# The layer-0 and layer-1 softmax division with one matmul for the reciprocal row, and a full fence behind the experts

## Chip, cores and metric

One Trainium2 chip, all 8 cores. Each core computes one of 8 batch entries with the same program. The metric is the device time in microseconds of the slowest core.

## The reference, cut to what matters

```
x = L0_attn_x                                   # (8, 2048, 1024)
xn = layernorm(x)                               # layer 0
q = xn @ Wq + bq;  k = xn @ Wk + bk;  v = k     # 16 heads of 64
attn = softmax(q k^T * 1024**-0.5);  att0 = attn v
moe0 = sum over the top 2 of 8 experts of w_e * relu(xn @ W1[e]) @ W2[e]
x = x + att0 + moe0
xn = layernorm(x)                               # layer 1
q, k, v with 16 query heads and 4 key/value heads, rotary q and k
att1 = softmax(causal(q k^T / 8)) v @ Wo
ffn1 = xn @ (alpha * ternary(weight))^T + bias
x = x + att1 + ffn1
```

## The kernel before, in words

x is held transposed in SBUF, as 8 chunks of 128 features by 2048 tokens, in fp32 (`xTs`), and the normalized copy in bf16 (`xnTs`). The stages follow one another: layer norm, attention of layer 0, the experts, layer norm, attention of layer 1, the ternary layer together with the output projection. Each engine has one queue, written out in the order of the calls of `pb.op`; class `PB` works out waits from the names that each operation reads and writes. `fence` takes a snapshot of the counters of all semaphores, and the first write of any name after it waits for that snapshot; a wait that an engine has already made is not repeated (`on`). The fence behind the experts (L785) leaves out the four counters of the weight conversion: `gp` (GpSimd's own operations), `pga` and `pgb` (its loads) and `ppw` (its stores). That conversion runs on GpSimd through the attention of layer 0 and the experts: it loads fp32 expert weights, casts them to bf16 (L699, L716) and stores them to DRAM, from where SP's queue loads them for the expert matmuls (L747, L768). All conversions are put into GpSimd's queue before the experts' loop.

Attention works on a pair of heads (`h12` 0 and 1) and a tile of 512 queries (`tau`, 4 of them), for 8 pairs per layer, in steps of 128 keys (`attn_stream_gen`): 16 steps for every tile of layer 0; 4, 8, 12 and 16 in layer 1, which is causal. A step has two score matmuls (L338) into PSUM banks 0 and 1, or 2 and 3 in odd steps, one exp over both on ScalarE (L360), in layer 1's last four steps of a tile a mask multiply per head on VectorE (L371), and two value matmuls (L350) of the step before, which accumulate in bank 4 and bank 5. The stationary side of these has 65 columns: 64 of the head and one of ones, so row 64 of the bank is the sum of the exps, by which the tile has to be divided.

The division of a tile is called a fin, one for each head. Both stand in the queues behind the second step's score matmuls of the next tile and ahead of that tile's first value matmul, which writes the same banks 4 and 5 (`flush`, called at `kc == 1`; the last tile's comes at the end of the pair). A fin is: Ln and Exp with scale -1 on ScalarE (L442 and L445, in layer 1 L1057 and L1060), which gives the reciprocal as a row of 512 in fp32; on VectorE a cast to bf16, `hi` (L448, L1063), and the subtraction row minus `hi`, `lo` (L450, L1065); on TensorE two matmuls of a row of ones with `hi` and with `lo` (L452 and L456, L1067 and L1071), which copy the row to 128 partitions and add the two parts in PSUM; on VectorE the copy to SBUF (L460, L1075) and the multiply of the head's 64 rows (L467, L1077), in layer 0 with an add into x (L471). The copy waits for the matmul that names the bank as written; before, that is the `lo` one. In layer 0 the projections of the next pair (`prologue_chunks`: L493, L514, and `norms` with L535) are woven in, one chunk for three steps of the stream. In layer 1 each pair begins with its own weights' cast (L1001), query projection (L1008) and norms.

Of the kernel before, what the change touches and what calls it, by code (L numbers as in the profile page):

```python
# [11 lines left out]
ALU = mybir.AluOpType  # L12
# [20 lines left out]
class PB:  # L33
# [19 lines left out]
    def fence(self, exempt=(), skip_sems=()):  # L53
        snap = [(s, self.cnt[s]) for s in self.cnt if s not in skip_sems]
        self.last_fence = snap
        self.fence_exempt = set(exempt)
        if hasattr(self, "ready"):
            for k, st in self.ready.items():
                if k not in exempt:
                    st["fence"] = snap  # L60
# [90 lines left out]
def build_nc(stages=ALL_STAGES, dbg=None):  # L151
# [29 lines left out]
    with ExitStack() as ctx:  # L181
        pb = PB(nc, ctx)
# [11 lines left out]
        onesb = sb("onesb", [1, NT], BF16)  # L194
# [8 lines left out]
        bank = [bankA[:, i * NT:(i + 1) * NT] for i in range(4)] + \  # L203
# [6 lines left out]
        for dc in range(DCH):  # L210
# [10 lines left out]
                            writes=["onescol"])  # L221
# [163 lines left out]
        def emit_attn0(xn_done):  # L385
# [11 lines left out]
            rrow = lsb("rrow0", [1, 2 * NT], F32)  # L397
# [18 lines left out]
                   reads=["bqbf"])  # L416
# [18 lines left out]
            def mk_fin(h12, tgt_fn):  # L435
                def fin():
# [13 lines left out]
                    pb.op("vector", lambda e: e.tensor_tensor(lo, rr, hi, ALU.subtract),  # L450
                          reads=[f"rrow{h12}", f"rhi{h12}"], writes=[f"rlo{h12}"])
                    pb.op("tensor", lambda e: e.matmul(  # L452
                        bank[bb][:, :], onesb[0:1, 0:128], hi, start=True, stop=False),
                        reads=[f"rhi{h12}", "onesb"],
                        wait=pb._dep_waits((), [f"b{bb}"]))
                    pb.op("tensor", lambda e: e.matmul(  # L456
                        bank[bb][:, :], onesb[0:1, 0:128], lo, start=False, stop=True),
                        reads=[f"rlo{h12}", "onesb"], writes=[f"b{bb}"])
# [148 lines left out]
        def emit_moe0(xn_done):  # L607
# [177 lines left out]
            pb.fence(skip_sems=("gp", "pga", "pgb", "ppw"))  # L785

        def emit_attn1(xn_done):
# [209 lines left out]
            for hp in range(DCH):  # L997
# [52 lines left out]
                def mk_fin1(h12, ytgt, ybase, t0):  # L1050
                    def fin():
# [13 lines left out]
                        pb.op("vector", lambda e: e.tensor_tensor(lo, rr, hi, ALU.subtract),  # L1065
                              reads=[f"rrow{h12}", f"rhi{h12}"], writes=[f"rlo{h12}"])
                        pb.op("tensor", lambda e: e.matmul(  # L1067
                            bank[bb][:, :], onesb[0:1, 0:128], hi, start=True, stop=False),
                            reads=[f"rhi{h12}", "onesb"],
                            wait=pb._dep_waits((), [f"b{bb}"]))  # L1070
                        pb.op("tensor", lambda e: e.matmul(  # L1071
                            bank[bb][:, :], onesb[0:1, 0:128], lo, start=False, stop=True),
                            reads=[f"rlo{h12}", "onesb"], writes=[f"b{bb}"])
# [283 lines left out]
```

How the kernel before makes its waits and increments, by code:

```python
            def body(eng):  # L131
                for w, fn, incs in ops:
                    for s, c in w:
                        eng.wait_ge(sems[s], c)
                    ins = fn(eng)
                    for s, n in incs:
                        ins.then_inc(sems[s], n)
```

## Time and profile before

| | us |
|---|---|
| median of two runs | 7008.85 (6994.83 to 7022.87) |
| profiled execution | 7003.67 |
| its span, slowest core | 7002.1 (the others 6975.4 to 6999.3) |
| mean granted TensorE clock of each core | 0.877 to 0.879 |

The profile shows one execution on the slowest core. PE is TensorE's matmuls, PEld its weight loads, DVE VectorE, ACT ScalarE, POOL GpSimd; a line number is that of the kernel before. Behind an operation, "idle before <-releaser" says how long its engine stood still ahead of it, and whose end let it go. The granted clock is a share of 2.4 GHz. A busy share is a mean over stages that differ; what a change in one stage is worth is read from that stage.

### The profile page before, as it was taken

The page shows a single profiled execution, that of the slowest core. Times are in us where ns is not written, and L with a number is a line of the kernel's source. Part 1 is how long each engine was busy: PE and PEld are TensorE (multiplying, and loading weights), DVE is VectorE, ACT ScalarE, POOL GpSimd, SP SyncE. Part 2 cuts the span into 40 slices and gives each one's busy share as a digit, 9 for nine tenths or more (in the row PEclk, how much of TensorE's full clock was granted, in tenths as well). Part 3 has the DMA queues.
Part 4 walks back from the last instruction along what each step waited for, and adds up shares of the span by engine and source line. Part 5 has one row for each costly group of instructions (what it writes and reads, how often), then busy time and mean ns, then how long its engine had stood idle before and what let it go on. Part 6 is the DMA issues. An engine that isn't in the chain of part 4 may idle for free.

```text
span 7002.1 us, 83439 instructions; the slowest of 8 cores (6975.4 to 7002.1 us)
## 1 busy us (share of the span) xinstructions
PE 5351.8 (76%) x23303; PEld 2147.3 (31%) x23303; DVE 1439.3 (21%) x2660; ACT 1924.9 (27%) x2813; POOL 1060.5 (15%) x1169
## 2 busy tenths in 40 slices
PE   3566666646999989999999999999999435555536
PEld 0222222213444334444434444444444011111102
DVE  5222222222011010100101010101011633333336
ACT  0355555541211111111111212121111024545530
POOL 0233333332222222222222200000000000000000
PEclk9887787768999999999999999999999566767768
DMA  1534434346777777776777743444444000000011
GB/s 61 166 109 128 132 121 139 110 162 186 230 242 220 215 238 225 229 255 218 220 255 212 221 147 145 149 149 149 151 151 151 6 22 3 4 6 4 4 53 68
DMA packets 205108, 989.73 MB, mean 141 GB/s; under 512 B 23014, under 2 KB 33518, under 8 KB 137082
## 3 DMA queue, kind: packets, MB, share of 16 engines
q1 hardware_dynamic: 92922, 573.29, 24.0%
q0 software_dynamic: 111744, 411.09, 19.7%
q8 instruction: 210, 3.44, 0.2%
q14 instruction: 232, 1.90, 0.1%
HBM read 841.69 MB, written 142.61 MB: 141 GB/s over the span
## 4 chain that ended last, share of the span: by engine, by line
PE 59%; DMA 12%; ACT 11%; DVE 11%; issue 6%; DVEq 0%; ACTq 0%; SPq 0%; POOL 0%; POOLq 0%
PE bankA L747 22%; PE bankA L768 22%; ACT exp L360 7%; DMA w2buf<-sw 5%; DMA w1buf<-sw 5%; PE bankB L350 4%; PE bankA L338 2%; PE bank L493 2%; ACT rtmpB L919 1%; PE bankA L1124 1%; PE bankA L1225 1%; DVE rhl L450 1%; DVE rb L460 1%; DVE rb L1075 1%; DVE xnTs L292 1%
## 5 line engine op out<-in xcount | busy, mean ns | idle before, releaser
L768 PE MATMUL bankA<-hid,w2buf 128*128 128x512 bf16 x8192 | 1801.5, 382 | 102.0 <-DMA w2buf<-sw 73.0
L747 PE MATMUL bankA<-xnTs,w1buf 128*128 128x512 bf16 x8192 | 1806.4, 382 | 69.5 <-DMA w1buf<-sw 69.1
L755 ACT ACTIVATE hid<-bankA 128x512 bf16<-128x512 f32 x1024 | 611.3, 597 | 3148.1 <-PE bankA L747 3148.1
L768 PEld LDWEIGHTS bankA<-hid,w2buf 128*128 128x128 bf16 x8192 | 799.3, 98 | 1104.2 <-issue 171.1
L747 PEld LDWEIGHTS bankA<-xnTs,w1buf 128*128 128x128 bf16 x8192 | 799.8, 98 | 1085.4 <-issue 156.4
L360 ACT ACTIVATE exp<-bankA,colpool 128x1024 bf16<-128x1024 f32 x832 | 907.7, 1113 | 492.7 <-PE bankA L338 460.3
L776 DVE TENSOR_TENSOR mtmp<-bankA,cbs 128x512 f32<-128x512 f32 x256 | 177.1, 692 | 3403.3 <-PE bankA L768 3403.3
L716 POOL CAST castb<-stg 128x1024 bf16<-128x1024 f32 x256 | 269.2, 1051 | 1466.3 <-DMA stg<-l0w 1466.3
L699 POOL CAST castb<-stg 128x2048 bf16<-128x2048 f32 x128 | 245.3, 1917 | 1041.0 <-DMA stg<-l0w 1041.0
L110 POOL DMA_DIRECT2D stg<-l0w x384 | 332.2, 865 | 221.6 <-DVE wkbf L310 203.5
L350 PE MATMUL bankB<-exp,vG 128*65 128x512 bf16 x640 | 259.5, 469 | 131.8 <-DVE exp L371 75.4
L110 POOL DMA_DIRECT2D sw<-castb x384 | 210.2, 547 | 211.1 <-POOL castb L716 140.7
L815 POOL IOTA invfr<- 1x128 f32 x1 | 0.2, 241 | 1580.8 <-DVE c L818 1580.8
L448 DVE CAST rhl<-rrow 1x512 bf16<-1x512 f32 x64 | 34.4, 537 | 869.0 <-ACT rrow L445 869.0
L110 POOL DMA_DIRECT2D outT<-xTs x8 | 4.2, 537 | 1364.3 <-DVE xTs L1135 1364.3
L780 DVE TENSOR_TENSOR xTs<-xTs,mtmp 128x512 f32<-128x512 f32 x256 | 184.3, 720 | 27.3 <-DVE mtmp L776 0.9
L452 PE MATMUL bankA<-rhl,onesb 1*128 1x512 bf16 x64 | 33.4, 523 | 187.8 <-DVE rhl L448 187.8
L371 DVE TENSOR_TENSOR exp<-exp,cmaskS 128x512 bf16<-128x512 bf16 x256 | 97.3, 422 | 338.2 <-ACT exp L360 338.2
L350 PE MATMUL bankB<-exp,vA0b 128*65 128x512 bf16 x256 | 108.7, 425 | 61.7 <-ACT exp L360 56.0
L350 PE MATMUL bankB<-exp,vA0a 128*65 128x512 bf16 x256 | 107.5, 420 | 60.8 <-ACT exp L360 55.0
L1067 PE MATMUL bank<-rhl,onesb 1*128 1x512 bf16 x64 | 36.1, 564 | 152.5 <-DVE rhl L1063 152.5
L338 PE MATMUL bankA<-qT,kT 64*128 64x512 bf16 x640 | 150.7, 468 | 0.1
(218 smaller groups left out, 3242.2 us busy)
## 6 DMA issues: line engine op xcount, KB each, us to landing
w1buf<-sw SPq DMA_DIRECT2D x256, 1024.0 KB, 6.8
w2buf<-sw SPq DMA_DIRECT2D x256, 1024.0 KB, 6.8
stg<-l0w POOLq DMA_DIRECT2D x128, 1024.0 KB, 7.6
stg<-l0w POOLq DMA_DIRECT2D x256, 512.0 KB, 5.8
sw<-castb POOLq DMA_DIRECT2D x128, 512.0 KB, 3.7
sw<-castb POOLq DMA_DIRECT2D x256, 256.0 KB, 3.6
xTs<-xT SPq DMA_DIRECT2D x8, 1024.0 KB, 16.8
wtf<-l1wt SPq DMA_DIRECT2D x16, 512.0 KB
```

What stands on the lines that cost most here:

```text
L110: self.on(qeng, lambda e, o=out, i=in_: e.dma_start(o, i), wait=w, inc=[(sem, 16)])
L338: lambda e, kc=kc, h12=h12, q4=q4, t=t: e.matmul(bank[q4][:, :], t["klhsT"](kc, h12), t["qrhs"][h12], start=True, stop=True),
L350: lambda e, kp=kp, h12=h12, q4=q4, t=t, nkc=nkc: e.matmul(bank[4 + h12][0:65, :], t["vap"](kp, h12), t["expb"][:, q4 * NT:(q4 + 1) * NT], ...
L360: lambda e, pp=pp, t=t: e.activation(t["expb"][:, pp * NT:(pp + 2) * NT], bankA[:, pp * NT:(pp + 2) * NT], AF.Exp, bias=t["negcol"]),
L493: e.matmul(bnk[:, :], wbf[:, dc * 1024 + hp * 128: dc * 1024 + (hp + 1) * 128], xnch(dc)[:, t0:t0 + NT], start=(dc == 0), stop=False),
L699: pb.op("gpsimd", lambda e, slot=slot: e.tensor_copy(castb[:, 0:2048], stg[:, slot * 2048:(slot + 1) * 2048]), reads=[f"stg{slot}"], write ...
L716: pb.op("gpsimd", lambda e, slot=slot: e.tensor_copy(castb[:, 0:1024], stg[:, slot * 2048:slot * 2048 + 1024]), reads=[f"stg{slot}"], writ ...
L747: e.matmul(bnk[:, :], w1buf[:, slot * 4096 + dc * NT + fp * 128: slot * 4096 + dc * NT + (fp + 1) * 128], xnch(dc)[:, t0:t0 + NT], start=( ...
L755: pb.op("scalar", lambda e, f=f, bnk=bnk: e.activation(hid[:, f * NT:(f + 1) * NT], bnk[:, :], AF.Relu), reads=[bkkey], writes=[f"hid{f % ...
L768: e.matmul(bnk[:, :], w2buf[:, slot * 4096 + fc * 128:slot * 4096 + (fc + 1) * 128], hid[:, fc * NT:(fc + 1) * NT], start=(fc == 0), stop= ...
L776: pb.op("vector", lambda e, bnk=bnk, mslot=mslot: e.tensor_tensor(mtmp[:, mslot * NT:(mslot + 1) * NT], bnk[:, :], cbs[:], ALU.mult), read ...
L780: pb.op("vector", lambda e, dc=dc, t0=t0, mslot=mslot: e.tensor_tensor(xch(dc)[:, t0:t0 + NT], xch(dc)[:, t0:t0 + NT], mtmp[:, mslot * NT: ...
```

## The change

In both fins the subtraction that makes `lo` and the matmul with `lo` go away. The `hi` matmul starts and ends the accumulation, and now names the bank as written, so the copy waits for it. The reciprocal that is multiplied with is then one rounded to bf16. `fence` loses its argument `skip_sems`, and the fence behind the experts covers all counters.

```diff
--- before.py
+++ after.py
@@ -50,8 +50,8 @@
         self.cnt[name] += n
         return self.cnt[name]
 
-    def fence(self, exempt=(), skip_sems=()):
-        snap = [(s, self.cnt[s]) for s in self.cnt if s not in skip_sems]
+    def fence(self, exempt=()):
+        snap = [(s, self.cnt[s]) for s in self.cnt]
         self.last_fence = snap
         self.fence_exempt = set(exempt)
         if hasattr(self, "ready"):
@@ -447,15 +447,10 @@
                         reads=[f"rrow{h12}"], writes=[f"rrow{h12}"])
                     pb.op("vector", lambda e: e.tensor_copy(hi, rr),
                           reads=[f"rrow{h12}"], writes=[f"rhi{h12}"])
-                    pb.op("vector", lambda e: e.tensor_tensor(lo, rr, hi, ALU.subtract),
-                          reads=[f"rrow{h12}", f"rhi{h12}"], writes=[f"rlo{h12}"])
                     pb.op("tensor", lambda e: e.matmul(
-                        bank[bb][:, :], onesb[0:1, 0:128], hi, start=True, stop=False),
-                        reads=[f"rhi{h12}", "onesb"],
+                        bank[bb][:, :], onesb[0:1, 0:128], hi, start=True, stop=True),
+                        reads=[f"rhi{h12}", "onesb"], writes=[f"b{bb}"],
                         wait=pb._dep_waits((), [f"b{bb}"]))
-                    pb.op("tensor", lambda e: e.matmul(
-                        bank[bb][:, :], onesb[0:1, 0:128], lo, start=False, stop=True),
-                        reads=[f"rlo{h12}", "onesb"], writes=[f"b{bb}"])
                     rbs = rb2[:, h12 * NT:(h12 + 1) * NT]
                     pb.op("vector", lambda e: e.tensor_copy(rbs, bank[bb][:, :]),
                           reads=[f"b{bb}"], writes=[f"rb{h12}"])
@@ -782,7 +777,7 @@
                             mtmp[:, mslot * NT:(mslot + 1) * NT], ALU.add),
                             reads=[f"mtmp{mslot}", f"x{dc}"], writes=[f"x{dc}"])
             lctx.close()
-            pb.fence(skip_sems=("gp", "pga", "pgb", "ppw"))
+            pb.fence()
 
         def emit_attn1(xn_done):
             yctx = ExitStack()
@@ -1062,15 +1057,10 @@
                             reads=[f"rrow{h12}"], writes=[f"rrow{h12}"])
                         pb.op("vector", lambda e: e.tensor_copy(hi, rr),
                               reads=[f"rrow{h12}"], writes=[f"rhi{h12}"])
-                        pb.op("vector", lambda e: e.tensor_tensor(lo, rr, hi, ALU.subtract),
-                              reads=[f"rrow{h12}", f"rhi{h12}"], writes=[f"rlo{h12}"])
                         pb.op("tensor", lambda e: e.matmul(
-                            bank[bb][:, :], onesb[0:1, 0:128], hi, start=True, stop=False),
-                            reads=[f"rhi{h12}", "onesb"],
+                            bank[bb][:, :], onesb[0:1, 0:128], hi, start=True, stop=True),
+                            reads=[f"rhi{h12}", "onesb"], writes=[f"b{bb}"],
                             wait=pb._dep_waits((), [f"b{bb}"]))
-                        pb.op("tensor", lambda e: e.matmul(
-                            bank[bb][:, :], onesb[0:1, 0:128], lo, start=False, stop=True),
-                            reads=[f"rlo{h12}", "onesb"], writes=[f"b{bb}"])
                         rbs = rb2[:, h12 * NT:(h12 + 1) * NT]
                         pb.op("vector", lambda e: e.tensor_copy(rbs, bank[bb][:, :]),
                               reads=[f"b{bb}"], writes=[f"rb{h12}"])
```

## Rows read from the trace of the kernel before

**Rows 1.** The page: busy time, granted clock in 40 slices, chain by engine.
```profile
PE 5351.8 (76%) x23303; PEld 2147.3 (31%) x23303; DVE 1439.3 (21%) x2660; ACT 1924.9 (27%) x2813; POOL 1060.5 (15%) x1169
PEclk9887787768999999999999999999999566767768
PE 59%; DMA 12%; ACT 11%; DVE 11%; issue 6%; DVEq 0%; ACTq 0%; SPq 0%; POOL 0%; POOLq 0%
```

**Rows 2.** By stretch: length, busy PE, PEld, DVE, ACT, POOL, clock, DMA share, GB/s.
```profile
290.00:1541.00 1251.00, 797.08 (x3635) 263.83 (x3633) 280.42 (x425) 676.71 (x912) 416.84 (x450) 0.79 0.41 128
5790.00:6768.00 978.00, 542.95 (x1670) 138.26 (x1670) 325.60 (x666) 509.09 (x602) 0.00 (x0) 0.70 0.01 4
```

**Rows 3.** Timeline, one flush of layer 1: start us, us, engine, line, [idle <-releaser].
```profile
6053.21 0.41 DVE L1063 CAST rhl<-rrow 1x512 bf16<-1x512 f32 x1 [4.20 <-ACT rrow L1060]
6053.68 0.63 ACT L1060 ACTIVATE rrow<-rrow 1x512 f32<-1x512 f32 x1
6053.73 0.68 DVE L1065 TENSOR_TENSOR rhl<-rrow,rhl 1x512 bf16<-1x512 f32 x1
...
6053.77 0.58 PE L1067 MATMUL bank<-rhl,onesb 1*128 1x512 bf16 x1 [2.94 <-DVE rhl L1063]
...
6054.55 0.58 PE L1071 MATMUL bank<-rhl,onesb 1*128 1x512 bf16 x1 [0.21 <-DVE rhl L1065]
6055.24 0.69 DVE L1075 COPY rb<-bank 128x512 f32<-128x512 f32 x1 [0.83 <-PE bank L1071]
...
6056.64 0.40 DVE L1063 CAST rhl<-rrow 1x512 bf16<-1x512 f32 x1
...
6057.98 0.58 PE L1071 MATMUL bank<-rhl,onesb 1*128 1x512 bf16 x1 [0.20 <-DVE rhl L1065]
...
6060.29 0.61 PE L350 MATMUL bankB<-exp,vG 128*65 128x512 bf16 x1 [1.17 <-DVE yT L1077]
...
6061.59 1.11 ACT L360 ACTIVATE exp<-bankA,colpool 128x1024 bf16<-128x1024 f32 x1 [6.14 <-PE bankA L338]
```

**Rows 4.** Groups by line, both subtractions: count | busy us, mean ns | idle.
```profile
L450 DVE TENSOR_TENSOR rhl<-rrow,rhl 1x512 bf16<-1x512 f32 x64 | 48.7, 761 | 7.4 <-DVE rhl L448 0.9
...
L1065 DVE TENSOR_TENSOR rhl<-rrow,rhl 1x512 bf16<-1x512 f32 x64 | 43.6, 681 | 6.6
```

**Rows 5.** Waits: engine, line and tile, releaser: us in total, times, longest.
```profile
DVE rb L1075 <- PE bank L1071: 53.1, 64, 1.2
DVE rb L460 <- PE bankA L456: 50.7, 63, 1.2
...
PE bank L1008 <- DVE wq1bf L1001: 24.3, 8, 7.6
```

**Rows 6.** Waits in 1700 to 3500 us; from the timeline, GpSimd's next work.
```profile
PE bankA L768 <- DMA w2buf<-sw: 58.5, 38, 7.1
PE bankA L747 <- DMA w1buf<-sw: 53.4, 37, 5.7
...
5575.15 0.24 POOL L815 IOTA invfr<- 1x128 f32 x1 [1580.84 <-DVE c L818]
```

**Rows 7.** Table by stretch (columns as rows 2), then TensorE's timeline.
```profile
1469.00:1480.00 11.00, 3.01 (x7) 0.53 (x5) 6.05 (x10) 4.55 (x6) 3.19 (x3) 0.58 0.49 154
1485.00:1499.00 14.00, 10.34 (x46) 2.64 (x44) 0.00 (x0) 12.18 (x12) 5.25 (x6) 1.00 0.44 152
...
1449.62 0.61 PE L338 MATMUL bankA<-qT0b,kT0b 64*128 64x512 bf16 x2
1451.15 0.61 PE L338 MATMUL bankA<-qT0b,kT0b 64*128 64x512 bf16 x2
...
1486.24 0.39 PE L338 MATMUL bankA<-qT0b,kT0b 64*128 64x512 bf16 x2
...
1488.62 0.39 PE L338 MATMUL bankA<-qT0b,kT0b 64*128 64x512 bf16 x2
...
1531.52 0.37 PE L452 MATMUL bankA<-rhl,onesb 1*128 1x512 bf16 x1 [1.96 <-DVE rhl L448]
```

## Prediction

> **What bounds the kernel now.** I read the page first: TensorE is busy for 5351.8 us of 7002.1 and the chain that ended last runs through TensorE for 59%, but also 11% through ScalarE and 11% through VectorE [rows 1]. The strip of the granted clock says where: in the dense middle (the experts of layer 0) it is at 9 or more tenths, in the two attention stages it is lower. The table by stretch puts numbers to that: the attention of layer 0 with its projections (290 to 1541 us) has TensorE busy for 797 of 1251 us at a mean clock of 0.79, the attention of layer 1 (5790 to 6768 us) 543 of 978 us at 0.70 [rows 2]. So there no engine is full; waits between engines set the time. I went into the timeline to find them. Where one query tile ends and the next begins, both heads of the pair are divided by their sums: one flush, two "fins". The rows of one flush of layer 1 [rows 3] are a strictly serial ladder: ScalarE's Exp, the cast to the high half (DVE L1063), the subtraction that makes the low half (DVE L1065), two matmuls (L1067 high, L1071 low), the copy out of PSUM (L1075), the multiply (L1077), then the same for the other head, and only then the next value matmul (L350 at 6060.29). TensorE executes in order and stands in the flush; ScalarE has no exp to do from 6055.44 to 6061.59, since no new scores come. Nothing covers the ladder.
>
> **The subtraction and the low matmul.** They are removed 128 times: 4 query tiles x 8 head pairs x 2 heads in each layer; the groups of the two subtraction lines have 64 members each [rows 4]. I take one rung of the ladder from starts in [rows 3]. Before: high cast at 6053.21, subtraction at 6053.73, low matmul at 6054.55, copy at 6055.24: cast to copy 2.03 us. The high matmul starts at 6053.77, that is 0.56 us after the cast, and it overlaps the subtraction; only the low one releases the copy. Afterwards the high matmul has the flag that the copy waits for. It is as long as the low one (0.58 us both), so the copy follows it by the same 6055.24 - 6054.55 = 0.69 us. After: 0.56 + 0.69 = 1.25 us. Saved: 2.03 - 1.25 = 0.78 us; by the starts of the two matmuls, 6054.55 - 6053.77, it is the same 0.78. It is not 0.68 + 0.58 (the two removed durations), since the high matmul already ran under the subtraction.
>
> Does the second head save as much? Its cast (6056.64) waits in VectorE's queue for the first head's multiply, so it moves up by 0.78; its own inputs are ready, ScalarE's second Exp having begun at 6053.68 and taken 0.63 us, done at 6054.31. The moved cast would start at 6055.86, 1.5 us later than that. The second rung is as long as the first (cast at 6056.64 to low matmul at 6057.98, 1.34 us, as 6053.21 to 6054.55), so it gives 0.78 again, and the last value matmul, L350 at 6060.29, is released by the second multiply. So a flush is shorter by 2 x 0.78 = 1.56 us, and 64 flushes by 99.8 us.
>
> Layer 0 has the same rungs with an add after each multiply, so there is still more slack before the second cast. There GpSimd's casts of the expert weights run beside VectorE, and VectorE's instructions that touch SBUF alone are stretched now and then. The subtraction has a share of that: its mean is 761 ns in layer 0 against 681 in layer 1 [rows 4]. Those 0.08 us go with it, 64 x 0.08 = 5.1 us. The bounds are nothing (the stretch is met by the next instruction instead) and 5.1; I take the full 5.1.
>
> **Is every flush on the path?** The copy waits for the low matmul in 63 of 64 cases in layer 0, and in all 64 in layer 1, 0.8 us each [rows 5]: no fin finds VectorE occupied by something else. Eight flushes of layer 1 are not followed by scores but by the next pair's query projection; it waits for VectorE's cast of the weights (L1001), which is queued behind the last multiply, 24.3 us in 8 times [rows 5]. That moves up too. In layer 0 the last flush of a pair stands before the next pair's value projection and the norms; TensorE stands in it in the same way, and the norms queue behind the add on VectorE. The loads on SP's queue that follow layer 0's attention wait for the fence at its end, which names the last matmul and the last add, so they move with it.
>
> **The fence after the experts.** It now also lists the four counters of the weight conversion. GpSimd, which does that work, stands idle for 1580.84 us before 5575.15, thus since 3994.3 [rows 6], while the experts, whose end the fence marks, need all of the converted weights before they can end; each of these waits is met when it is reached. The queues behind them are VectorE's first layer-norm cast, TensorE's and ScalarE's first work of that stage, each with at most four waits that find the counter long there; the next fence asked for the same counters anyway, and a wait already made is not repeated. The cost is nothing, at most about 1 us.
>
> **Given back.** Layer 0's attention ends 49.9 + 5.1 = 55 us sooner, while the conversion of the weights on GpSimd and its DMA keep their pace. Another 55 us of expert work then lies beside that traffic. In 1700 to 3500 us TensorE waits 58.5 + 53.4 = 111.9 us for weights, 6.2% [rows 6]. 55 x 0.062 = 3.4 us come back. The bounds are 0 and that sum doubled.
>
> **The sum.** 7003.7 (this execution; its span is 7002.1) - 99.8 - 5.1 + 3.4 = 6902.2 us. The median of the two runs shown is 7008.85, 5 us above the profiled execution, and they span 28 us; I leave the forecast at 6902.2, which is 1.5% below the median. 2% is about what a measurement of this kernel can tell from no change, and the saving falls short of it.
>
> **The clock, which the sum leaves alone.** In the stretch of a flush (1469 to 1480 us) the granted clock is 0.58 on average, and it is 1.00 from 1485 on; in between TensorE resumes at the low level [rows 7]. At 1.2 GHz one key step of the stream is 1.53 us (score matmuls at 1449.62 and 1451.15), at 2.4 GHz two steps are 2.38 us (1486.24 and 1488.62), 1.19 each [rows 7]. So the some three slow steps after a flush (5 us from 1480 to 1485) cost 3 x 0.34 = 1.0 us. The change touches this on both sides: the standstill is shorter by 1.56 us, and it has two matmuls of 0.58 us fewer in it. The standstill is some 11 us (1469 to 1480) in this flush, and over 9 remain, so I expect the clock to fall in it as before, and to come back after as many steps. An error of one step per flush either way is 64 x 0.34 = 22 us; I widen the range by that. The Trainium skill (TensorE: Matmul & The Clock Gate, What's actually happening) says that the slow clock is the default and that activity releases it; by that rule the removed matmuls are not pure waste. The 0.58 in the flush agrees with it. What it would do here is worked out in the clock rivals below.
>
> **Rivals.** (a) The clock comes back later: with less work in the flush, another three slow steps follow. 64 x 1.0 = 64 us of the 101 are lost: 6966. For it: layer 1 has TensorE little busy and a mean of 0.70 already. Against: the removed matmuls lie in the standstill, and not in the dense stretch ahead of the recovery. Chance 7%. (b) The clock hardly comes back at all, and this ends slower. There are 8 x 4 x 16 + 8 x (4 + 8 + 12 + 16) = 832 key steps and some 3 x 64 = 192 are slow now; if the other 640 were slow, 640 x 0.34 = 218 us: 7120. It passes the kernel of before once 4.7 more steps per flush (1.6 / 0.34) are slow. Against it: TensorE is back at 1.00 behind this flush [rows 7]. 2%. (c) The clock is kept through the shorter flush: 1.0 us and twice 0.2 us for the remaining high matmuls (0.58 in [rows 3], 0.37 at 1531.52 in [rows 7]), 64 x 1.4 = 90 us more: 6812. For it: the matmul at 1531.52 took 0.37, so the clock holds for a while. Against: over 9 us of standstill remain. 4%. (d) Only one head of two saves, because the second is held by something that I don't see: 50 us, 6952. The 1.5 us of slack speak against it. 5%. That the change does nothing here is excluded by the 127 waits for the low matmul.
>
> **Chances.** Sum as forecast, with one clock step either way: 82%, its own range 6870 to 6930. (a) 7, (b) 2, (c) 4, (d) 5. A range of 6865 to 6955 takes in (d) and leaves out (a), (b), (c) and the tails of the forecast (some 4), 17 in 100. Faster by over 2% means under 6868.7: (c) and a tail of the forecast, 0.08. Slower by over 2% (7149) needs more than (b): 0.01. Within 2%: 0.91.
>
> **What would show it.** In the profile after: cast to copy 1.25 us in L1063 and L1075's places, no second matmul; the copies wait some 0.8 us for the high matmul; stage lengths 1251 less 55, 978 less 50, the experts longer by 3; nothing new in the waits at the start of the second layer-norm; granted clock within 0.02 of 0.79 and 0.70. Wrong would be: flushes shorter by 0.8 instead of 1.6 (d), or flushes as forecast and key steps of 1.53 us in greater or smaller number (a to c).

## The result, and the profile after

| | before | changed |
|---|---|---|
| median of all executions, us | 7180.69 (10) | 6957.34 (11) |
| lowest to highest, us | 6990.8 to 7674.6 | 6904.6 to 7539.29 |
| ratio of the executions compared | 1 | 0.9869, 95% interval 0.9821 to 0.9917 |
| profiled execution and its span, us | 7003.67, 7002.1 | 6900.59, 6899.0 |

Both medians contain executions in which some cores ran at a lower TensorE clock (five of the changed kernel's, 7266 to 7539 us); the ratio and every number below are from the others ("the executions" from here on). The change makes the kernel 1.3% faster, less than the 2% that the prediction took as the least it could tell from no change, and that sign and size were forecast (1.5%). The forecast of 6902.2 lies within 2 us of the profiled execution, which is luck: that execution is the fastest of the 15 of the changed kernel told of below. The range, 6865 to 6955, was missed: the median is 2.3 us above its upper end. What was wrong is therefore the level and its spread, and the experiments have to say whether the mechanism was right on its own account.

The page of the changed kernel, as [rows 1]: busy time, granted clock in 40 slices, chain by engine.

```profile
PE 5271.8 (76%) x23175; PEld 2134.0 (31%) x23175; DVE 1364.6 (20%) x2532; ACT 1925.1 (28%) x2813; POOL 1061.6 (15%) x1169
PEclk9888787778999999999999999999999666776768
PE 61%; DMA 12%; ACT 11%; DVE 9%; issue 6%; DVEq 0%; ACTq 0%; SPq 0%; POOL 0%; POOLq 0%
```

TensorE and VectorE each have 128 instructions fewer, the 128 matmuls and the 128 subtractions. VectorE's share of the chain went from 11 to 9%, TensorE's from 59 to 61%. The strip keeps its shape: dense middle, lower clock in the attention stages at either side.

One flush of layer 1 on the timeline (start, duration, engine, line of the changed kernel, in brackets the idle time and who ended it). L1058 is the high cast, L1060 the high matmul, L1065 the copy, L1067 the multiply, L338 the scores:

```profile
6035.84 0.41 DVE L1058 CAST rhl<-rrow 1x512 bf16<-1x512 f32 x1 [3.66 <-ACT rrow L1055]
6036.31 0.63 ACT L1055 ACTIVATE rrow<-rrow 1x512 f32<-1x512 f32 x1
6036.40 0.58 PE L1060 MATMUL bank<-rhl,onesb 1*128 1x512 bf16 x1 [2.96 <-DVE rhl L1058]
...
6037.09 0.69 DVE L1065 COPY rb<-bank 128x512 f32<-128x512 f32 x1 [0.83 <-PE bank L1060]
6037.88 0.68 DVE L1067 TENSOR_TENSOR yT<-bankB,rb 64x512 bf16<-64x512 f32 x1
6038.49 0.40 DVE L1058 CAST rhl<-rrow 1x512 bf16<-1x512 f32 x1
6039.04 0.58 PE L1060 MATMUL bank<-rhl,onesb 1*128 1x512 bf16 x1 [2.06 <-DVE rhl L1058]
...
6041.35 0.61 PE L350 MATMUL bankB<-exp,vG 128*65 128x512 bf16 x1 [1.17 <-DVE yT L1067]
6041.89 0.10 PEld L338 LDWEIGHTS bankA<-qT,kT 64*128 64x128 bf16 x2 [0.43 <-issue]
...
6043.43 0.61 PE L338 MATMUL bankA<-qT,kT 64*128 64x512 bf16 x2
...
6044.96 0.61 PE L338 MATMUL bankA<-qT,kT 64*128 64x512 bf16 x2
...
6046.05 0.10 PEld L338 LDWEIGHTS bankA<-qT,kT 64*128 64x128 bf16 x2 [0.41 <-issue]
```

Against [rows 3]: cast at 6035.84, copy at 6037.09, so 1.25 us from cast to copy where it was 2.03. The second cast to the last value matmul (L350, 6041.35) is 2.86 us, before 6060.29 - 6056.64 = 3.65. The whole from first cast to last value matmul is 5.51 us, before 7.08: 1.57 us shorter. The steps behind it still run at the low level (score matmuls 1.54, 1.53 us apart) until the third, 1.09, which is where the clock is back at 2.4 GHz. Over all flushes it is the same: of 1024 score matmuls of layer 0 and 640 of layer 1, 132 and 242 took longer than 0.5 us before (medians of the 8 cores), and 140 and 238 do after.

Waits (in total, times, longest) and groups of VectorE by line (count, busy, mean ns), to set beside [rows 5] and [rows 4]:

```profile
DVE rb L1065 <- PE bank L1060: 52.6, 64, 0.8
DVE rb L455 <- PE bankA L450: 50.2, 63, 1.2
...
L448 DVE CAST rhl<-rrow 1x512 bf16<-1x512 f32 x64 | 38.1, 596 | 873.2 <-ACT rrow L445 873.2
L1058 DVE CAST rhl<-rrow 1x512 bf16<-1x512 f32 x64 | 26.4, 412 | 107.6 <-ACT rrow L1055 107.1
```

The copies wait 0.8 us each for the one matmul that is left, as many times as before. The high casts of layer 0 (L448) have a mean of 596 ns on this core, those of layer 1 412.

The stages, each from the first start of one line to the last start of another, as the median of the 8 cores (lowest and highest core), in us:

| stage | before | changed, first profile | changed, second profile |
|---|---|---|---|
| attention of layer 0: first projection to last add | 1370.8 (1365 to 1386) | 1316.3 (1312 to 1325) | 1311.9 (1304 to 1319) |
| experts: to their last add | 3887.7 (3872 to 3904) | 3876.4 (3864 to 3907) | 3886.2 (3880 to 3912) |
| layer norm, angles, keys and values of layer 1 | 313.7 | 312.7 | 312.6 |
| attention of layer 1: first query projection to last multiply | 1010.8 (1010.5 to 1012) | 958.2 (957 to 960) | 959.4 (957 to 960) |
| ternary layer and output projection | 207.8 | 207.4 | 207.5 |

The time left both attention stages, by 54.5 and 52.6 us. The experts' stage differs by more from core to core (43 us), and from one profile to the next (10 us), than the 3.4 us by which it was expected to grow.

### The profile page after: what moved, and what is told of

It reads as the page before. It is cut to its first block, busy times and chain, and to the rows that moved or that the text cites. A ratio compares the mean times of both kernels' runs of the same rounds, so it can differ in the third digit from the quotient of the medians.

```text
span 6899.0 us, 82752 instructions; the slowest of 8 cores (6848.3 to 6899.0 us)
## 1 busy us (share of the span) xinstructions
PE 5271.8 (76%) x23175; PEld 2134.0 (31%) x23175; DVE 1364.6 (20%) x2532; ACT 1925.1 (28%) x2813; POOL 1061.6 (15%) x1169
## 4 chain that ended last, share of the span: by engine, by line
PE 61%; DMA 12%; ACT 11%; DVE 9%; issue 6%; DVEq 0%; ACTq 0%; SPq 0%; POOL 0%; POOLq 0%
PE bankA L742 22%; PE bankA L763 22%; ACT exp L360 7%; DMA w2buf<-sw 5%; DMA w1buf<-sw 5%; PE bankB L350 5%; PE bankA L338 2%; PE bank L488 2%; ACT rtmpB L914 1%; PE bankA L1114 1%; PE bankA L1215 1%; DVE rb L455 1%; DVE rb L1065 1%; DVE xnTs L292 1%; DVE t1s L289 1%
## 5 line engine op out<-in xcount | busy, mean ns | idle before, releaser
L350 PE MATMUL bankB<-exp,vG 128*65 128x512 bf16 x640 | 256.1, 464 | 132.7 <-DVE exp L371 75.8
L448 DVE CAST rhl<-rrow 1x512 bf16<-1x512 f32 x64 | 38.1, 596 | 873.2 <-ACT rrow L445 873.2
L350 PE MATMUL bankB<-exp,vA0b 128*65 128x512 bf16 x256 | 109.2, 427 | 62.5 <-ACT exp L360 57.6
L350 PE MATMUL bankB<-exp,vA0a 128*65 128x512 bf16 x256 | 108.4, 423 | 60.4 <-ACT exp L360 55.1
L1060 PE MATMUL bank<-rhl,onesb 1*128 1x512 bf16 x64 | 36.5, 570 | 152.7 <-DVE rhl L1058 152.7
L338 PE MATMUL bankA<-qT,kT 64*128 64x512 bf16 x640 | 149.0, 464 | 0.0
```

Source lines behind the costliest of these rows:

```text
L338: lambda e, kc=kc, h12=h12, q4=q4, t=t: e.matmul(bank[q4][:, :], t["klhsT"](kc, h12), t["qrhs"][h12], start=True, stop=True),
L350: lambda e, kp=kp, h12=h12, q4=q4, t=t, nkc=nkc: e.matmul(bank[4 + h12][0:65, :], t["vap"](kp, h12), t["expb"][:, q4 * NT:(q4 + 1) * NT], ...
```

## Experiments

**Each layer alone.** The edit is the diff's for one of the two fins; the fence stays as before.

```diff
-pb.op("vector", lambda e: e.tensor_tensor(lo, rr, hi, ALU.subtract), ...)
-pb.op("tensor", lambda e: e.matmul(bank[bb][:, :], onesb[0:1, 0:128], lo, start=False, stop=True), ...)
```

> The subtraction and the low matmul are gone in the fins of layer 0 alone. Ladder theory: layer 0's attention, from the first projection to the last add (1371 us in the kernel before, 1320 in the changed one, medians of 8 cores), takes 1320 us, layer 1's attention (first query projection to last multiply, 1011 before, 958 after) stays at 1011. Total about 51 us under the kernel before, ratio 0.993. Rival, the two layers' savings lean on each other or on the fence: layer 0 is not at 1320, or layer 1 moves too.

Measured: ratio 0.9915 (0.9854 to 0.9975). The attention of layer 0 took 1316.5 and 1319.5 us on the two cores of the profiled execution that can be compared, layer 1's 1011.0 and 1011.7.

> The subtraction and the low matmul are gone in the fins of layer 1 alone. Ladder theory: layer 1's attention 958 us, layer 0's 1371 us, total about 52 us under the kernel before, ratio 0.9925. If part of layer 0's gain of the changed kernel is lost again in the experts, this kernel is as good as or better than the one with layer 0 alone by the sum of the stages; if not, the same within 5 us.

Measured: ratio 0.9898 (0.9798 to 0.9998), from two executions, which is too wide to settle whether it is 2% and to tell this kernel from the last. The stages say more: layer 1's attention 957.9 us, layer 0's 1373.8, the experts 3895.3. So the two layers' savings stand each in its own stage, and neither needs the other.

**The fence alone.**

```diff
-pb.fence(skip_sems=("gp", "pga", "pgb", "ppw"))
+pb.fence()
```

> Only the fence behind the experts takes the four counters in. Theory: nothing, the stretch from the last add of the experts to layer 1's first query projection is 313.7 us (before) within 1 us, total ratio 1.000. Rival, the fence costs: that stretch grows by more than 1 us. The stage is 312.8 us in the changed kernel, 0.9 us shorter than before; if the fence makes that, this kernel has it too.

Measured: ratio 0.9997 (0.9968 to 1.0026), the stretch behind the experts 313.2 us, 0.5 under the kernel before's. The fence costs nothing that can be seen, as forecast; the 1.0 us by which that stretch differs between the kernels is not settled by this and is of the size of its scatter (312.7 to 313.9 by core). The experts' stage took 3901.5 us here and 3895.3 in the last kernel, though nothing ahead of it differs from the kernel before, where it took 3887.7: these 8 and 14 us are scatter, and a measure of what this stage can show.

**Only the subtraction gone.** The low matmul stays and adds a row of zeros, so it has nothing to wait for.

```diff
-pb.op("vector", lambda e: e.tensor_tensor(lo, rr, hi, ALU.subtract), ...)
+pb.op("vector", lambda e: e.memset(rhl[:], 0.0), ...)   # once per layer
```

> Of the pair only the subtraction goes; the low matmul stays and adds a row of zeros, set once, so the reciprocal is the rounded one as in the changed kernel. Ladder theory: the low matmul now starts right behind the high one, by the 0.43 us that one 512-column matmul takes at 1.2 GHz (back-to-back score matmuls in this trace), so the copy comes 0.78 - 0.43 = 0.35 us earlier than before at the low clock, 0.78 - 0.22 = 0.56 at the full one: 128 x 0.35 to 0.56 = 45 to 72 us, layer 1's attention 985 to 988 us, layer 0's 1343 to 1348. Rival, the gain is the subtraction's own time (0.68 to 0.76 us on VectorE): the stages come out like the changed kernel's less 0.1 us per fin, 965 and 1330. Rival, the gain is the matmul's: the stages stay at 1011 and 1371.

Measured: ratio 0.9881 (0.9837 to 0.9925); layer 1's attention 986.8 us, layer 0's 1339.3. One second fin of layer 1 on its timeline (L1065 cast, L1067 high, L1071 zero row, L1075 copy, L1077 multiply, in this kernel's lines):

```profile
6036.80 0.41 DVE L1065 CAST rhl<-rrow 1x512 bf16<-1x512 f32 x1
6037.35 0.58 PE L1067 MATMUL bank<-rhl,onesb 1*128 1x512 bf16 x1 [2.41 <-DVE rhl L1065]
6037.73 0.63 PE L1071 MATMUL bank<-rhl,onesb 1*128 1x512 bf16 x1
6038.47 0.69 DVE L1075 COPY rb<-bank 128x512 f32<-128x512 f32 x1 [1.26 <-PE bank L1071]
6039.26 0.68 DVE L1077 TENSOR_TENSOR yT<-bankB,rb 64x512 bf16<-64x512 f32 x1
```

The zero row starts 0.38 us behind the high one and the copy 1.67 us behind the cast: 2.03 before, 1.25 without either. So 24.0 of layer 1's 52.6 us go with the wait for the subtraction and 28.6 with the matmul. Neither rival holds: the saving of one rung isn't an instruction's duration, it is the distance on the path. Layer 0 came out 4 us better than the bracket.

**The rest of the flush: clock.** The added matmuls write the bank that the high matmul then overwrites, and are read by nobody.

```diff
+for _ in range((8, 10)[h12]):    # layer 1: (10, 8), with kT1 in the place of wkbf
+    pb.op("tensor", lambda e: e.matmul(bank[bb][:, :], wkbf[:, 0:128], xnch(0)[:, 0:NT], start=True, stop=True), ...)
 pb.op("tensor", lambda e: e.matmul(bank[bb][:, :], onesb[0:1, 0:128], hi, start=True, stop=True), ...)
```

> The changed kernel with matmuls that nobody reads ahead of each high matmul (8 and 10 in layer 0, 10 and 8 in layer 1; 128x512, into the same bank, which the high matmul then overwrites), so that TensorE works through the flush. Clock theory: a flush's cost has a second part beside the ladder, the steps at 1.2 GHz behind it. If work in the flush keeps the clock at 2.4 GHz, 3 steps x 0.34 us and two high matmuls x 0.2 us are saved per flush: 64 x 1.4 = 90 us, layer 1's attention 913 us, layer 0's 1271 us, granted clock in both clearly over 0.81 and 0.73. Rival, the clock does not answer to such work, or the added matmuls at the low clock (0.43 us each, 18 of them 7.7 us) outlast the ladder: the stages come out at 958 and 1316 or longer by up to 64 x 3 us.

Measured: layer 1's attention 939.3 us, layer 0's 1287.8; one execution, 6893.5. By stretch (length; busy PE, PEld, DVE, ACT, POOL; granted clock, DMA share, GB/s), both attention stages of one core of the changed kernel:

```profile
167.40:1489.90 1322.50, 837.20 (x3920) 285.75 (x3920) 261.50 (x458) 710.07 (x976) 426.60 (x460) 0.81 0.43 131
5709.80:6666.60 956.80, 512.48 (x1648) 134.74 (x1648) 291.47 (x622) 521.22 (x625) 0.00 (x0) 0.73 0.02 4
```

and of the one with the filling:

```profile
166.70:1452.40 1285.70, 924.83 (x4496) 328.11 (x4496) 252.24 (x459) 708.62 (x976) 412.32 (x449) 0.90 0.42 131
5699.30:6633.90 934.60, 614.67 (x2224) 185.62 (x2224) 291.34 (x623) 518.72 (x625) 0.00 (x0) 0.84 0.02 5
```

The granted mean goes from 0.81 and 0.73 to 0.90 and 0.84, the score matmuls over 0.5 us from 140 and 238 to 84 and 190 (medians of the cores), and the stages shorten by 28.5 and 18.9 us. A flush on TensorE's timeline (L1066 are the added ones, L1070 the high matmuls):

```profile
6016.14 2.33 PE L1066 MATMUL bank<-xnTs,kT 128*128 128x512 bf16 x10
6019.18 0.37 PE L1070 MATMUL bank<-rhl,onesb 1*128 1x512 bf16 x1 [0.71 <-DVE rhl L1063]
6019.49 1.90 PE L1066 MATMUL bank<-xnTs,kT 128*128 128x512 bf16 x8
6021.61 0.37 PE L1070 MATMUL bank<-rhl,onesb 1*128 1x512 bf16 x1 [0.23 <-DVE rhl L1063]
...
6023.72 0.38 PE L350 MATMUL bankB<-exp,vG 128*65 128x512 bf16 x1 [1.40 <-DVE yT L1077]
...
6024.90 0.39 PE L338 MATMUL bankA<-qT,kT 64*128 64x512 bf16 x2
...
6026.35 0.39 PE L338 MATMUL bankA<-qT,kT 64*128 64x512 bf16 x2
```

Both high matmuls take 0.37 us and the steps behind are at 2.4 GHz here; behind other flushes of the same core some steps are still at 1.2 GHz. TensorE is idle for 1.40 us again before the last value matmul; whether that is the reason is not shown. Clock theory holds in kind, and its size is about half of what was expected: 47 of 90 us. The rival of no answer falls. For the whole kernel a gain is not shown: the one execution is 7 us under the fastest of the changed kernel, and its experts' stage took 3930.5 us, 44 to 54 more than there.

**The rest of the flush: VectorE's queue.**

```diff
-for h12 in range(2):
-    if pending_fin[h12]:
-        pending_fin[h12]()
+gens = [pending_fin[h12]() for h12 in range(2) if pending_fin[h12]]
+for _ in range(3):               # cast | matmul, copy, multiply | add
+    for g in gens:
+        next(g, None)
```

> The changed kernel with the two heads' fins interleaved: both casts, then high matmul, copy and multiply of each head, then in layer 0 both adds. Queue theory: the second head's cast waited in VectorE's queue behind the first head's copy, multiply and add, though its input was there. Layer 1: first cast at 0, second cast after the second Exp at 1.2, first copy at 1.7, then multiply, copy, multiply, 0.8 us apart: the last value matmul comes 0.6 us earlier than now, 32 x 0.6 = 19 us, stage 939 us. Layer 0: the add (0.79 us and its stretches) leaves the path as well, 32 x 1.4 = 45 us, stage 1271 us. Total 64 us under the changed kernel. Rival, TensorE or ScalarE sets the flush's length and not VectorE's queue: no stage moves by more than 5 us.

Measured: layer 1's attention 932.0 us, layer 0's 1267.2; three executions, 6864.0 to 6878.0 us. The flush of layer 1 (L1062 cast, L1065 high matmul, L1070 copy, L1072 multiply, L352 value matmul):

```profile
5903.16 0.41 DVE L1062 CAST rhl<-rrow 1x512 bf16<-1x512 f32 x1 [3.66 <-ACT rrow L1059]
...
5904.37 0.41 DVE L1062 CAST rhl<-rrow 1x512 bf16<-1x512 f32 x1 [0.79 <-ACT rrow L1059]
5904.71 0.67 DVE L1070 COPY rb<-bank 128x512 f32<-128x512 f32 x1
5904.93 0.58 PE L1065 MATMUL bank<-rhl,onesb 1*128 1x512 bf16 x1 [0.62 <-DVE rhl L1062]
5905.48 0.68 DVE L1072 TENSOR_TENSOR yT<-bankB,rb 64x512 bf16<-64x512 f32 x1
5906.20 0.69 DVE L1070 COPY rb<-bank 128x512 f32<-128x512 f32 x1
...
5907.00 0.69 DVE L1072 TENSOR_TENSOR yT<-bankB,rb 64x512 bf16<-64x512 f32 x1
5907.83 0.61 PE L352 MATMUL bankB<-exp,vG 128*65 128x512 bf16 x1 [0.91 <-DVE yT L1072]
```

The second cast sits at 5904.37, in the gap in which the first copy waits, and the four instructions behind it run 0.7 to 0.8 us apart: 4.67 us from the first cast to the last value matmul, 5.51 in the changed kernel. That is 0.84 us, 27 us in 32 flushes, and the stage moved by 26.2. The queue theory holds and was sized too small (0.6 us): the first copy starts 1.55 us behind the first cast, where 1.7 was expected, and the three steps behind it are 2.29 us together and not 2.4.

Both together, with 8 and 4 added matmuls in layer 0, 10 and 4 in layer 1:

> Both of the last two at once, with 8 and 4 (layer 0) and 10 and 4 (layer 1) unread matmuls. If the two effects are separate, the stages drop by the sum of theirs: by both forecasts layer 1's attention 894 us, layer 0's 1226 us. If the shorter flush already keeps the clock, the filling adds less here than on its own; if the filling outlasts the shorter ladder, it costs.

Measured: 1255.6 and 917.9 us, where the sum of both forecasts was 1226 and 894; two executions of 6834.4 and 6839.4. The filling is worth 11.6 and 14.1 us here, 28.5 and 18.9 in the kernel with the longer flush. The parts are not additive. That the shorter standstill is the reason is not shown, since there are also fewer added matmuls: 12 and 14 in a flush where there were 18.

**A rung less.** Since the reciprocal is used as bf16 anyway, ScalarE can write it so, and the cast goes.

```diff
-pb.op("scalar", lambda e: e.activation(rr, rr, AF.Exp, scale=-1.0), ...)
-pb.op("vector", lambda e: e.tensor_copy(hi, rr), ...)
+pb.op("scalar", lambda e: e.activation(hi, rr, AF.Exp, scale=-1.0), ...)
```

> The interleaved fins, and the cast is gone too: ScalarE's second activation writes the reciprocal as bf16, and the high matmul waits for it. Ladder theory from the interleaved kernel's rows of layer 1 (second cast delays the first copy to 1.55 us after the first Exp, last value matmul 4.7 us after it): copy 0.8 us after the first Exp, then multiply, copy, multiply 0.8 us apart, last value matmul at 4.0: 0.75 us less per flush, 24 us, layer 1's attention 908 us. Layer 0 the same and 12 us for the casts' stretches: 1231 us. Total 60 us under the interleaved kernel, 6810 us. Rival, TensorE's slow steps behind the flush eat it: stages 932 and 1267 as before, or within 8 us of that.

Measured: 1228.7 and 901.5 us, within 3 and 7 us of the forecast, two executions of 6791.7 and 6794.7. The flush (L1057 Exp into bf16, L1061 matmul, L1066 copy, L1068 multiply, L352 value matmul):

```profile
5850.88 0.63 ACT L1057 ACTIVATE rhl<-rrow 1x512 bf16<-1x512 f32 x1
...
5851.66 0.58 PE L1061 MATMUL bank<-rhl,onesb 1*128 1x512 bf16 x1 [2.38 <-ACT rhl L1057]
...
5852.35 0.69 DVE L1066 COPY rb<-bank 128x512 f32<-128x512 f32 x1 [4.39 <-PE bank L1061]
...
5853.14 0.69 DVE L1068 TENSOR_TENSOR yT<-bankB,rb 64x512 bf16<-64x512 f32 x1
5853.86 0.69 DVE L1066 COPY rb<-bank 128x512 f32<-128x512 f32 x1
...
5854.65 0.69 DVE L1068 TENSOR_TENSOR yT<-bankB,rb 64x512 bf16<-64x512 f32 x1
5855.48 0.61 PE L352 MATMUL bankB<-exp,vG 128*65 128x512 bf16 x1 [0.91 <-DVE yT L1068]
```

From the end of the Exp (5851.51) to the last value matmul 3.97 us. A second time, with more executions:

> The kernel with the cast gone and the heads interleaved, for its ratio to the kernel before: by the stages of its first profile (1229 and 902 us against 1371 and 1011) 251 us less, of which the experts' stage gives back 10 to 30: ratio 0.965 to 0.97, faster by over 2%.

Measured: ratio 0.9688 (0.967 to 0.9706), stages 1232.2 and 901.8 us, the experts 3929.1. This version beats both kernels: 3.1% under the one before, as forecast.

And with 7 and 1 added matmuls in layer 0, 9 and 1 in layer 1:

> The same with unread matmuls ahead of the high ones (7 and 1 in layer 0, 9 and 1 in layer 1). In the interleaved kernel the filling gave 12 us in layer 0 and 14 in layer 1 (1267 to 1256, 932 to 918). If the clock gain is additive to the shorter ladder, the stages are 1219 and 894 us. Rival, with a shorter ladder the filling has less to give, or costs since it outlasts the wait: 0 or a loss against the kernel without it.

Measured: 1222.8 and 914.6 us, one execution of 6781.7. The filling still gives 6 us in layer 0 and costs 13 in layer 1, where nine matmuls outlast the wait: the first high matmul of a flush starts 0.78 us behind the end of the Exp (median of both layers' 64 flushes on one core), and 0.14 without the filling. Nor does layer 1 get its clock for it: 261 score matmuls over 0.5 us, 235 without. The rival is right there.

**The experts' traffic and the level.** The changed kernel again, three times:

> The changed kernel once more, beside the others of this call. Layer 0's attention 1316 us, layer 1's 958 us (medians of 8 cores), as in its first profile; the experts' stage anywhere in 3864 to 3907 us by core. If the level of the undisturbed executions, 6905 to 6957 us so far, is set by the experts' stage, its attention stages agree with the first profile within 4 us and the rest of any difference is in the experts.

> The changed kernel beside the others of this call. Attention stages 1316 and 958 us within 4 us (medians of undisturbed cores), the whole 1.0 to 1.6% under the kernel before, the experts' stage different from the first profile's by what its waits for w1buf and w2buf differ.

> The changed kernel on the same chip as the last. Undisturbed executions 6900 to 6960 us, a spread of 30 us or more, stages as in its first profile. The forecast's own number, 6902 us, is met by the fastest of them and lies under their middle, since it was made from one execution that was itself near the fast end of its kind.

Measured: the first, one execution of 6920.8 us, no stage that can be compared, so its expectation stays open. The second, four from 6904.3 to 6926.9, its stages in the table above; its experts' stage is 9.8 us longer than in the first profile, and its matmuls' waits for weights only some 3 (medians of the cores), so these waits don't explain the difference. The third, three from 6928.2 to 6949.6, ratio 0.9883 (0.9859 to 0.9908); its fastest is 26 us above the forecast's number, which was expected to be met; on the four cores that can be compared the experts took 3892 to 3924 us. With those of the result, the profiled one among them, that makes 15 executions: 6900.6 to 6957.3 us, middle 6920.8. The kernel before, over all its runs, has 23: 6990.8 to 7066.4, middle 7015.6. Now without the conversion beside the experts; all eight experts load the first one's weights, so the output is another one:

```diff
-for ex in range(NEXP):           # conversion
+for ex in range(1):
-    sw1_d[ex, fg], wsem, reads=[f"pp{ex}"], ...
+    sw1_d[0, fg], wsem, reads=["pp0"], ...     # sw2_d likewise
```

> The changed kernel, but only the first expert's weights are converted and all eight experts load these (so the experts' result is another one; loads and matmuls of the experts' loop keep their number and size). GpSimd's conversion and its DMA then end in layer 0's attention, near 610 us, and not near 4000. Two terms are read from it. First, theory: what makes the experts' stage 3864 to 3907 us long and different by core is the waits of its matmuls for w1buf and w2buf (120 to 144 us in sum per core in the changed kernel) under that traffic; without it these waits fall under 10 us and the stage is 3745 to 3760 us, with a spread over the cores under 8 us. Rival: the waits come from the experts' own loads, and stay. Second, theory: the stretches of VectorE's casts in layer 0 (mean 596 ns against 412 in layer 1) are GpSimd's casts beside them; without these, layer 0's attention is shorter by 64 x 0.18 (high casts) + 64 x 0.1 (adds) = 18 us, about 1298 us.

> The kernel in which all experts load the first one's weights (another result), now timed many times. Traffic theory: the 50 us by which undisturbed executions of the changed kernel differ (6904.6 to 6957.3) come from the conversion's traffic beside the experts' matmuls. Without that traffic the undisturbed executions lie within 15 us of each other, around 6700 us. Rival: they scatter by 30 us or more here as well; then the scatter is the chip's (clock, start) and not the traffic's.

The weights' waits of the changed kernel in 1700 to 3500 us (as [rows 6]), and its stretch of that time by engine (columns as above):

```profile
PE bankA L742 <- DMA w1buf<-sw: 53.3, 31, 4.8
PE bankA L763 <- DMA w2buf<-sw: 48.0, 36, 4.5
```

```profile
1700.00:3500.00 1800.00, 1684.87 (x7587) 740.82 (x7586) 181.19 (x247) 286.66 (x480) 449.82 (x495) 0.99 0.74 233
```

and the same stretch of the kernel with one conversion, with its high casts of layer 0:

```profile
1700.00:3500.00 1800.00, 1783.90 (x8195) 799.66 (x8194) 186.81 (x272) 303.28 (x508) 0.00 (x0) 1.00 0.41 150
...
L448 DVE CAST rhl<-rrow 1x512 bf16<-1x512 f32 x64 | 26.3, 411 | 878.9 <-ACT rrow L445 878.9
```

There the matmuls' waits for weights are 0.0 to 3.6 us per core over the whole experts' stage, against 120 to 144 in the changed kernel, and the stage is 3693.8 us (3689 to 3700) and 3692.1 in the second profile, against 3876 to 3886. So the conversion costs 183 to 194 us, more than the 116 to 141 that follow from the 3745 to 3760 us expected, of which the direct waits are some 130 to 135. The traces take the rest apart. In the experts' stage TensorE is busy for 3635 us in the changed kernel and for 3592 without the conversion, with the same 16592 matmuls (medians of the six cores whose records are complete), 42 us; its granted clock is 0.98 and 0.99 there. Another 13 us are longer waits for VectorE's work on the routing ahead of the expert matmuls. What in the conversion does it, its DMA, GpSimd's casts, or that here all experts read the same weights from DRAM, no run separates.

The stage's spread over the cores falls from 32 to 43 us to 7 to 11. The three executions are 6681.4, 6696.7 and 6699.0, 18 us apart, a little more than the 15 set as a bound. That is less than the 57 of the changed kernel, but those are 15 executions of several chips; on the chip of the two faster ones here the changed kernel's three span 21 us, where these two span 15. So that the traffic makes the spread between executions is not shown; what it makes is the difference between the cores in that stage.

The second half of the expectation failed in its size: the high casts' mean in layer 0 falls to 411 ns on this core, and over the 8 cores from a median of 547 to 435, so most of the stretches go with GpSimd's casts. That is 7 us in 64 casts, and the stage is 4 to 10 us shorter (1308.0 and 1305.9 against 1316.3 and 1311.9), not 18: the forecast had taken its 0.18 us from the core with the longest casts. The Trainium skill (SBUF — State Buffer, Who interferes with whom) says that VectorE and GpSimd share a port pair as an exclusive lock, for which VectorE asks in its two-port modes or with two SBUF inputs. The trace agrees: the cast, from SBUF to SBUF, reaches 2.11 us beside the conversion and never goes over 0.42 on this core in the kernel with one conversion, while the copy out of PSUM (L455) is 0.69 us in every one of its 64 cases with the conversion running.

## Why the prediction was right or wrong

- **One rung is 0.78 us.** Right. The flush above is 1.57 us shorter, and the low matmul's and the subtraction's shares come out at 28.6 and 24.0 us of layer 1's 52.6. The sum gave 49.9; the other 2.7 us come with a granted clock of 0.73, before 0.70, in that stage [rows 2], and no run takes them apart.
- **Both heads save, on every flush.** Right: each layer alone gives its stage's whole saving. Rival (d) would have left 25 us per layer.
- **The 5.1 us of stretched subtractions.** Layer 0 saved 54.5 and 58.9 us in two profiles, against 55.0. The total fits, but this term is not shown by it. The 0.08 us came from the slowest core; by the medians of the 8 cores the subtraction's mean was 727 ns in layer 0, 0.05 above layer 1's, which makes 3 us. And the high casts' mean went from 532 to 547 ns, so a part of the stretch may have been met by the next instruction, the lower bound's case.
- **The fence.** Right: 0.9997.
- **3.4 us given back by the experts.** Neither shown nor refuted for this change; the stage scatters by more. In the further kernels, which save more in layer 0, the stage was longer each time than in the kernel before, and by more than 6.2% of the time saved: with layer 0's attention 83 us shorter by 43 us, with 104 by 33, with 115 by 16, with 139 by 41, with 142 by 27, with 148 by 12. The two smallest are about the size of the scatter (8 and 14 us in the fence's experiment). The sizes do not follow the time saved but the waits for weights, which rose by 24, 18, 7, 25, 14 and 7 us, from 139 (medians of the cores). The term assumed that the conversion keeps its pace: its last cast, at 3937 to 4009 us by core before, is at 3964 to 4014 in the changed kernel, so here it did, but at 4002 to 4101 in the kernel with 139 us. Why it comes later there stays open.
- **The clock falls and comes back as before.** Right: slow steps behind the flush, then 1.09 us, and as many slow score matmuls over both layers, 378 against 374. Rivals (a), (b) and (c) did not come. From the first to the last score matmul of each layer the granted clock is 0.807 and 0.725, before 0.794 and 0.708 (medians of the cores), so it moved by less than the 0.02 that were given.
- **The level.** This is the step that failed. The prediction took "this execution" of 7003.7 us as its base, saw the median of two 5 us above it and left the forecast at 6902.2. The middle of the 23 executions is 7015.6, 12 us above the base, and the saving between the middles is 7015.6 - 6920.8 = 94.8 us where 101.5 were forecast. 12 and 7 us make the 19 by which the forecast lies under the changed kernel's middle. The 12 are the base's. The 7 cannot be put to a term: the two attention stages saved 107.1 us where 104.9 were forecast, so they lie in what is given back or in the scatter of the middles. The other 36 us up to the measured median come from what was said at the result: of eleven, the median is the slowest of the six that are compared. The range was built from the unknown prices of the change alone and had no term for the spread of one kernel's own executions: 57 us from 6900.6 to 6957.3, and 76 us before. That is more than the 22 us that it allowed for the clock; only its rivals were larger. The two runs shown, 28 us apart, had already said so.

## What to carry to other kernels

Price a removed instruction by the distance between the starts on the serial path, with the instruction it overlapped as the new last link, and not by its duration: here 0.78 us, for durations of 0.68 and 0.58. Then look at who queues behind it: interleaving the two heads and dropping the cast that the rounding had made needless gave another 144 us in the two attention stages, more than the change itself, though the experts' stage gave 28 to 53 of them back. And give the range of a blind forecast a term for the executions' own spread, and take its base from the middle of several executions.

## What was not expected of the hardware

- Matmuls that nobody reads made a stage shorter. With 18 of them per flush the granted clock of the attention stages rose from 0.81 and 0.73 to 0.90 and 0.84, and they were 47 us shorter, while the experts' stage was 44 to 54 us longer in the same execution; with the shortest flush the same trick cost 13 us in layer 1.
- The conversion costs the experts' stage 183 to 194 us, of which only some 130 to 135 appear as waits for weights; 42 more are TensorE being busy longer with the same matmuls.
- In the fins the multiply, which needs the copy just before it on VectorE, starts 0.77 to 0.80 us after the copy's start (6037.09 to 6037.88; 5904.71 to 5905.48), and an instruction that doesn't need the one before it starts 0.61 to 0.72 us after that one's start (multiply to cast, 6037.88 to 6038.49; multiply to the other head's copy, 5905.48 to 5906.20), though each of the first ones takes 0.67 to 0.69.
